# Giving the second projection its own PSUM bank and issuing one k gather from ScalarE's queue, in a fused attention and FFN layer on eight cores

## The diff under test

Three entries of the schedule change. The second projection (unit 0, k) writes bank 1 in place of bank 2. The k gather of unit 0 is issued by ScalarE, right after it has made that k's high part, and its third DMA still waits there for the low part. SyncE's list loses that gather, so its next step after q's gather of unit 0 is the load of the next x. The body of the gather moves into a function that both engines call; the waits, the sizes and the layout of the DMAs stay.

```diff
-        "xwxwppppvxvmeexm..."            # act
+        "xwxwppgppvxvmeexm..."
-        "ggxggmmwmzggumuxm..."           # sp
+        "gxggmmwmzggumuxm..."
 PE_BANKS = (
-    "62203546025240626134...
+    "62103546025240626134...
...
+ACT_GATHERS = 1
...
-            self.step("sp", ("gather", u, side), ("split_lo", "project", u, side),
-                      ("scores", u - 2, 2 * TILES - 1) if u >= 2 else ("gather", 0, 1) if u == 1 else None)
+            on_act = side == 1 and u < ACT_GATHERS
+            self.step("act" if on_act else "sp", ("gather", u, side), ("split_lo", "project", u, side),
+                      ("scores", u - 2, 2 * TILES - 1) if u >= 2 else None, stream="k gather" if on_act else "gather")
...
+        def gather(e, queue, key):
+
+            u, side = key
+            z = u % 2
+            rows = (q_rows, k_rows)[side][z]
+            e.wait_ge(s_hi, n_hi["split_hi", "project", u, side])
+            if u >= 2:
+                e.wait_ge(s_scores, n_scores["scores", u - 2, 2 * TILES - 1])
+            for r, part in (((0, 0), (2, 0), (1, 1)), ((0, 0), (1, 0), (2, 1)))[side]:
+                if part == 1:
+                    e.wait_ge(s_lo, n_lo["split_lo", "project", u, side])
+                e.ride(queue.dma_start, rows[r::4, :, :].bitcast(F32),
+                               (staged_hi, staged_lo)[part][:, side, :].bitcast(F32)).then_inc(s_gathered[z][side], 16)
...
-                elif kind == "gather":
+                elif kind == "gather" and plan.engine[step] == "sp":
...
+                    gather(e, sync, key)
...
+                elif kind == "gather" and plan.engine[step] == "act":
+
+                    gather(e, scalar, key)
```

More of the change, by code:

```diff
@@ L47 @@
     pe=dict(p="project", v="values", f="first", m="max_row", s="scores", a="pv", o="out", t="x1", g="gate_up", d="down", w="keep_warm"),
-    act=dict(x="split_hi x", p="split_hi project", m="split_hi max_row", t="split_hi x1", v="values_out", e="exp", a="pv_copy", n="attn_hi", h="tanh", u="h_hi", w="split_w_hi"),
+    act=dict(g="k gather", x="split_hi x", p="split_hi project", m="split_hi max_row", t="split_hi x1", v="values_out", e="exp", a="pv_copy", n="attn_hi", h="tanh", u="h_hi", w="split_w_hi"),
     dve=dict(x="split_lo x", p="split_lo project", m="split_lo max_row", t="split_lo x1", w="split_w", k="masks", y="as_float", r="row_max", c="combine", i="recip", b="residual1", j="stats1", h="silu", d="residual2", q="stats2", f="last_stats", l="last_apply"),
@@ L57 @@
     act=(
-        "xwxwppppvxvmeexmeeeeeemppveeaepmvaeeeeeeepmexexeaeeamepepevnemeeeeaeeamvpepneeameexexeeeepaemvepemeeeeae"
+        "xwxwppgppvxvmeexmeeeeeemppveeaepmvaeeeeeeepmexexeaeeamepepevnemeeeeaeeamvpepneeameexexeeeepaemvepemeeeeae"
         "evtmtneeppeeneaaeehehmuhhuheeaeuuhhuueuhhhumhhtuemuteuaunheeeehuhueenaeehmheuuhuheehueeeaahhnttuuhhuuhuu"
@@ L68 @@
     sp=(
-        "ggxggmmwmzggumuxmgsgzumiurmsggzimxuumggzmusuimszggimuurzgmgsiuumsimuruomsoiuusiroooooo"))
+        "gxggmmwmzggumuxmgsgzumiurmsggzimxuumggzmusuimszggimuurzgmgsiuumsimuruomsoiuusiroooooo"))
 PE_BANKS = (
-    "62203546025240626134226502460246240026420412570427402650742046204264026415260526042064215602426050265406"
+    "62103546025240626134226502460246240026420412570427402650742046204264026415260526042064215602426050265406"
     "25062406240563602426052065462046215624062506254062416207246026402720461372407240634063462046314623057420"
```

## The program it belongs to

```python
x = L0_attn_x                                    # (32, 512, 256), float32
qkv = x @ Wqkv                                   # 16 heads of 16
logits = einsum('bihd,bjhd->bhij', q, k) / 4 + slope[h] * (j - i)   # causal, then softmax
attn = softmax(logits) @ v;  x = layernorm(x + attn @ Wout)
gate, up = x @ (w_gate / 127).T, x @ (w_up / 127).T
x = layernorm(x + (silu(gate) * up) @ (w_down / 127).T)
```

## The kernel as it stood

| | before |
|---|---|
| time, median of 3 | 261.22 us |
| the profiled execution's own time | 261.59 us |
| its span (slowest core, core 3) | 259.8 us |
| spans of the eight cores | 257.1 to 259.8 us |
| PE busy | 244.9 us (94%) |
| DVE busy | 194.8 us (75%) |
| ACT busy | 151.6 us (58%) |
| POOL busy | 140.9 us (54%) |
| mean granted TensorE clock, core 3 | 0.978 |
| chain that ended last | PE 65%, POOL 10%, DVE 9%, DMA 7% |

### Its profile

One profiled execution on the slowest core, in us unless ns is written; L12 is line 12 of the kernel. 1 busy time (PEld: TensorE's weight loads), 2 busy tenths in 40 slices (PEclk: granted clock), 3 DMA queues, 4 the chain that ended last, 5 costly groups with the idle time before them and its releaser, 6 DMA issues.

```text
span 259.8 us, 5913 instructions; the slowest of 8 cores (257.1 to 259.8 us)
## 1 busy us (share of the span) xinstructions
PE 244.9 (94%) x2290; PEld 180.0 (69%) x2290; DVE 194.8 (75%) x377; ACT 151.6 (58%) x259; POOL 140.9 (54%) x242
## 2 busy tenths in 40 slices
PE   7699889989999999999999999999999999999991
PEld 2377456655566574676665886968696799999990
DVE  0528996679969659889567989987858158988965
ACT  2321286568876765865777547386887456244550
POOL 3760053225233327424857042885889829989584
PEclk9979999999999999999999999999999999899997
DMA  5999019532533451512520362001042012201112
GB/s 140 241 316 309 6 48 289 208 117 85 214 112 99 166 210 45 208 44 87 204 91 24 102 250 89 1 9 42 28 141 87 21 30 83 76 3 42 43 40 81
DMA packets 21127, 28.77 MB, mean 111 GB/s; under 512 B 4062, under 2 KB 11230, under 8 KB 20958
## 3 DMA queue, kind: packets, MB, share of 16 engines
q1 hardware_dynamic: 20364, 27.09, 31.1%
q0 software_dynamic: 192, 1.05, 1.7%
q10 hardware_dynamic: 544, 0.26, 0.6%
HBM read 11.09 MB, written 2.24 MB: 51 GB/s over the span
## 4 chain that ended last, share of the span: by engine, by line
PE 65%; POOL 10%; DVE 9%; DMA 7%; SPq 3%; ACT 3%; issue 2%; POOLq 0%; ACTq 0%; DVEq 0%
PE pair L311 65%; DVE row_max L311 6%; SPq L311 3%; POOL probs L311 3%; DMA probs<-L_attn_Wqkv 2%; DMA k_rows<-staged_lo 2%; ACT probs L311 2%; DMA recips<-recip_bounce 2%; POOL rstd L311 1%; POOL attn_lo L311 1%; POOL results L311 1%; POOL h_lo L311 1%; DMA attn<-pv_t 1%; POOL attn L311 1%; POOL x L311 1%
## 5 line engine op out<-in xcount | busy, mean ns | idle before, releaser
L311 DVE TENSOR_REDUCE row_max<-pair 128x2 f32<-128x1024 f32 (+2 forms) x80 | 94.5, 1217 | 16.8 <-PE pair L311 16.4
L311 ACT ACTIVATE probs<-pair 128x1024 f32<-128x1024 f32 x80 | 79.3, 1023 | 29.0 <-PE pair L311 28.2
L311 POOL TENSOR_SCALAR_AFFINE_SELECT probs<-probs 128x256 f32<-128x256 f32 (+1 forms) x112 | 48.5, 450 | 70.5 <-ACT probs L311 70.0
L311 DVE SCALAR_TENSOR_TENSOR h_fulls<-h_fulls,pair 128x256 f32<-128x256 f32 x96 | 39.2, 417 | 13.6 <-ACT h_fulls L311 11.5
L311 POOL TENSOR_TENSOR h_lo<-h_fulls,h_hi 128x256 fp32r<-128x256 f32 x48 | 34.5, 736 | 23.5 <-ACT h_hi L311 23.1
L311 PE MATMUL pair<-probs,v_ones 128*32 128x128 f32 (+3 forms) x512 | 40.7, 438 | 0.5 <-POOL probs L311 0.2
L311 PE MATMUL pair<-k_rows,q_rows 63*128 63x128 f32 (+3 forms) x256 | 36.2, 355 | 3.0 <-ACT v_ones L311 0.7
L311 PE MATMUL pair<-q_rows,k_rows 64*128 64x128 f32 (+3 forms) x256 | 36.4, 360 | 1.2 <-DVE row_max L311 0.4
L311 PEld LDWEIGHTS pair<-k_rows,q_rows 63*128 63x128 f32 x256 | 20.8, 186 | 14.3 <-issue 5.1
L311 PEld LDWEIGHTS pair<-q_rows,k_rows 64*128 64x128 f32 x256 | 20.3, 185 | 14.8 <-issue 4.5
L311 ACT ACTIVATE h_fulls<-pair 128x256 f32<-128x256 f32 x48 | 18.0, 382 | 18.4 <-PE pair L311 15.3
(11 more groups left out here) (78 smaller groups left out, 401.6 us busy)
## 6 DMA issues: line engine op xcount, KB each, us to landing
q_rows<-staged_hi SPq DMA_DIRECT2D x16, 256.0 KB, 2.5
k_rows<-staged_hi SPq DMA_DIRECT2D x16, 256.0 KB, 2.8
xt_sb<-x_turned SPq DMA_DIRECT2D x8, 256.0 KB, 3.5
q_rows<-staged_lo SPq DMA_DIRECT2D x8, 256.0 KB, 3.9
k_rows<-staged_lo SPq DMA_DIRECT2D x8, 256.0 KB, 3.0
attn<-pv_t SPq DMA_DIRECT2D x16, 128.0 KB
recips<-recip_bounce SPq DMA_DIRECT2D x8, 256.0 KB
x<-x SPq DMA_DIRECT2D x4, 512.0 KB, 4.3
```

What stands on the lines that cost most here:

```text
L311: made = issue(*args, **kw)
```

## Expected

The k gather was taken to cap the gain from removing TensorE's 1.49 us wait, with the row maxima and then TensorE bounding what follows: 261.22 - 1.1 = 260.1 us, range 258.7 to 261.7.

## On the chip

The edit cost 0.82% of the run time.

The changed kernel takes 263.33 us (median of 9 runs, 262.74 to 265.40) against 261.40 us (9 runs): a ratio of 1.0082, 95% interval 1.0047 to 1.0118. It is about 2 us slower (1.9 us by the medians, 2.1 by the ratio); 260.1 us was predicted, with 261.7 as the upper end. In some executions of any of these kernels the cores of one die show a lower granted clock and the time is longer; the ratios, and the times and mean spans that are compared, leave these out.

A forecast was written before the change was run, and what follows sets the result against it.

The forecast's parts named there:

- The step on the bank: Between the first two projections on TensorE: a bank of its own removes the wait from 11.38 to 12.87, 1.49 us.
- The cap: At VectorE's first row maximum, behind unit 1's k: the k gather limits the gain to 0.7 to 1.7 us, likeliest 1.1.
- the landing of the k rows: Unit 0's k gather, issued about 1.5 us earlier, lands at 18.0 to 19.3 us in place of 19.23.
- The step on the clock: Third projection, at 1.2 GHz from 14.5 to 17.1 us: may stay at 2.4 GHz without the pause, up to 1.3 us.
- The strongest way to the other side: Early x load and q's gather hold k's rows to about 21 us: 0.5 us late plus 1.3 clock, about 263.0 us.

## Review

### Why the prediction was wrong

**The main cause of the slower time** is that the load of the next x, 512 KB, was released ahead of unit 0's k rows (the rows that TensorE's first pass and unit 1's k wait for) and took transfer time from them. SyncE's list was "gather q, gather k, load x"; with the k gather gone to ScalarE's list, x moved up by one place and out of its wait. The load went out at 13.7 us in place of 16.5 (medians of the cores), the k rows were there at 20.48 in place of 19.09, the first exponential came 2.8 us later, and the kernel took 263.33 us in place of 261.40. Putting x ahead of the k gather in the kernel before, with one queue and the old bank, gave 263.79 us (ratio 1.0088). Holding x back in the changed kernel gave 262.07 us (ratio 0.9993).

**The step on the bank was right, the size of the gain in part by luck.** The prediction said that a bank of its own removes the 1.49 us in which TensorE waited for VectorE to empty the first projection, and that the gain is capped by the k gather at about 1.1 us. With the bank alone the kernel took 260.43 us, ratio 0.9956, some 1.2 us less. The cap is real too: the k rows came only 0.55 us earlier (18.54 for 19.09), and the mean core span fell by about as much (258.5 to 257.9 us). So the mechanism gave some 0.55 us per core, half of the 1.1; the rest of the 1.2 us is in the slowest cores, and no run shows why.

**The step that failed is the landing of the k rows.** The prediction saw that the k gather would be issued about 1.5 us earlier, that x would go out near 14.4 us and that x would share the engines with the gathers, and still put the landing at 18.0 to 19.3 us, no later than before; it named the sharing and gave it no price. The issue did move by 1.6 us: the last third of the gather went out at 14.25 us in place of 15.87 (medians of the cores). But it took 5.5 us from there to the landing in place of 2.7, and the rows were there at 20.48 us. Measured, x early instead of held back costs 1.66 us of landing (18.82 to 20.48), and half of it early 1.09 us. Against the 0.55 us that the bank gains, this turns the sign. An estimate of the price was at hand: the row of the kernel before that showed the engines 0.81 busy at 310 GB/s makes 383 GB/s when full, and 512 KB at that rate are 1.4 us. While full, the engines of the changed kernel carried 403 GB/s (18 to 22 us) or 246 GB/s (16 to 18 us), which by the same estimate makes 1.3 or 2.1 us.

**A queue of its own is no lane of its own.** I expected the k rows to profit from no longer standing behind q. In the slowest core of the changed kernel, between 18 and 20 us, ScalarE's queue moved 0.39 MB and SyncE's 0.42 MB, while TensorE waited only for the first. With x held back and k on its own queue the last third went out at 14.81 us and the rows were there at 18.82; with both gathers on one queue and the bank alone it went out at 15.39 and they were there at 18.54 us. The earlier issue bought nothing. "DMA: Bandwidth & Descriptors" of the Trainium skill says, in "Issuing engines are not separate DMA queues", that transfers issued by different engines run on the same 16 DMA engines and interleave, and in "Queues, rings and completion order" that each of these takes turns between the queues packet by packet. The nearly even 0.39 and 0.42 MB agree. In the last 1.5 us before the rows were there (20 to 21.5 us) the split was not even, 0.15 MB against 0.45 MB, and SyncE's queue had gone on from x, which had landed by 20.7 us, to unit 1's q rows; why ScalarE's queue got the smaller share there is open. Putting x ahead on one queue in the kernel before made the rows as late (20.92 us) with no second queue.

**The step on the clock was half right, and what it is worth stays in part open.** The prediction hoped for up to 1.3 us at the third projection, from a half-clock stretch that it read in one core; five of the eight cores of the kernel before show none between 11 and 17 us, so there was little to win in most. In the strongest case against it, it counted 1.3 us for a half-clock stretch behind the wait. The half clock did appear: all eight cores fell toward 1.2 GHz in 20 to 28 us, one core in the kernel before. But 12 filler matmuls in the idle stretch kept the clock at 2.4 GHz in all eight cores, and the kernel still took 264.26 us, ratio 1.0082. And the kernel with the bank alone had four cold cores and was the fastest. The filler took about 0.4 us off the mean core span (260.2 to 259.7) and 1.2 us off the start of the first exponential in the profiled executions; why so little of that reached the end, or whether the filler has a cost of its own, stays open. Low clock and long span do go together: in the nine runs of the changed kernel the 36 core spans with a mean clock under 0.984 average 261.0 us and the other 36 average 259.3 us. That does not show the clock as the cause, since a core whose rows come late also idles and falls.

**The strongest way to the other side was the one that happened.** It said 263.0 us if the early x load holds the k rows back to about 21 us. It had too small a chance, 0.13 for a slower kernel. Of its two terms the lateness was undersized (0.5 us, measured 1.4 us for the rows) and the clock, by what the filler gave back, oversized (1.3 us, measured 0.4 us of mean span). That the two errors nearly cancel to its 263.0 us is luck. A late start carries to the end nearly whole: over the eight kernels measured, the k rows came between 18.54 and 21.05 us and the mean core span went from 257.9 to 260.4 us, within 0.4 us of one for one against the kernel before (19.09 and 258.5).

### What to carry to other kernels

When a step is taken out of an engine's fixed list, look at what moves up behind it: here a load nobody waited for overtook the rows that everybody waited for. Where the transfer engines are near full, order the transfers by who needs them first, and price each one that moves ahead at its bytes over the rate that the profile shows. Full engines have no fixed rate: they carried 246 GB/s in one stretch and 403 in another, so take the rate of the stretch, or both as bounds. Try the two halves of such a change apart: the bank alone was worth 0.44%, and the gather alone, with x pulled ahead by it, lost 0.67%.

### What the runs showed of the hardware that was not expected

- TensorE ran at half clock for some 3 to 10 us around and behind the landing of the k rows. Filling the idle stretch with 12 matmuls, which kept the clock at full there, did not change the kernel's time: ratio 1.0082 with the half clock and 1.0082 with the filler. The two differ in the filler as well as in the clock, so the price of the half clock alone is not shown.
- Full transfer engines carried very different rates: 224 GB/s (1.07 busy, 18 to 20 us, slowest core of the kernel before), 246 GB/s (0.98, 16 to 18 us) and 404 GB/s (1.05, 18 to 20 us, both in the slowest core of the changed kernel).
- The issue of a transfer is not of one length. The first two thirds of the k gather took ScalarE 1.25 to 2.43 us in the eight cores of the changed kernel, and SyncE 1.16 to 1.48 us in the kernel before; but with the bank alone, when they went out earlier, SyncE too took up to 1.95 us, so it is not ScalarE as such. The longest:

```profile
11.44 2.43 ACTq L313 DMA_DIRECT2D k_rows<-staged_hi  x2
```

 In that core (core 1 of the changed kernel) the gather was issued 3 us earlier than in the slowest core, x too went out ahead of its last third, and the rows were there only 1.25 us earlier, at 20.23 us. Early issue bought little of the landing.
